# A graph kernel whose last propagation hop is made in three parts of its columns, with norm, attention step and masked maxima beside the sums

### What is the reference?

```python
# layer 0, three hops over the weighted edges
acc = emb = x
for _ in range(3):
    emb = segment_sum(edge_vals[:, None] * emb[edge_col], edge_row, num_segments=3125)
    acc = acc + emb
x = layernorm(x + acc / 4)

# layer 1, GAT with H = 4 heads of 32 features
Wh = x @ W.T + b
a_src = Wh @ att_src.T
a_dst = Wh @ att_dst.T
e = a_src[src] + a_dst[dst]
e = where(e > 0, e, 0.2 * e)
e = e - max(e)                 # one maximum over all edges and heads
exp_e = exp(e)
denom = segment_sum(exp_e, src)
alpha = exp_e / (denom[src] + 1e-16)
out = segment_sum(Wh[src][:, None, :] * alpha[:, :, None], dst)
```

### What does the change do?

The first two hops are made in two halves of their columns (chunks 0 to 3, then 4 to 7), so that the first half is copied out and transposed during the second. The third hop is made in three parts: chunk 0, chunks 1 and 2, chunks 3 to 7. After each row tile of a part, TensorE takes one step of the norm and of the linear step of the part before. The maxima are taken over the columns of one part at a time: 75 units (3 parts by 25 tiles) of 4 instructions, where there were 25 units of 4. Tiles of C now come by GpSimd's DMA queue, the 50 units of the first two parts through four small places beside the loads of A. The maxima of all tiles and heads are kept, and `a_src` is added once at the end. The sum of the last hop and the running sum is made by two products with the centring matrix and a quarter of it, in place of a VectorE instruction. The block boundary between the hops and the maxima goes away. GpSimd clears the spent semaphores in a later block. The core of the diff:

```diff
+HALF = NC // 2
+PARTS = ((0, 1), (1, 3), (3, NC))
...
+    WIDTH, WIDE = HALF * CHUNK, 5 * CHUNK
+    PLACES, WIDE_PLACES = 6, 3
+
+    def __init__(self):
+        self.halves = [(hop, half, t) for hop in range(HOPS - 1) for half in range(2) for t in range(NT)]
+        self.parts = []
+        for part, (lo, hi) in enumerate(PARTS):
+            at_once = self.WIDE // ((hi - lo) * CHUNK)
+            self.parts += [(part, t, min(at_once, NT - t)) for t in range(0, NT, at_once)]
+        self.all = len(self.halves) + len(self.parts)
...
+    SLOTS, SLOT = 4, 2 * CHUNK
+    SLOT_BASE = 6000
+    EARLY = 2 * NT
...
+        def own_bank(c):
+
+            return {0: 3, 1: 0, 2: 1, 3: 0, 4: 1, 5: 3, 6: 4, 7: 5}[c]
+
+        def shared_bank(c):
+            return 4 if c == 0 else 2
...
+                for n, (hop, half, t) in enumerate(loads.halves):
+                    slot, base, times = place(n)
+                    if n >= loads.PLACES:
+                        sp.wait_ge(s_used, n - loads.PLACES + 1)
+                    sp.dma_start(flat[:, base:base + loads.WIDTH],
+                                 st["AT"][t:t + 1, :, half * loads.WIDTH:(half + 1) * loads.WIDTH].rearrange("a p n -> p (a n)")).then_inc(s_loaded[slot], 16)
...
+                before = len(loads.halves)
+                for i, (part, t, count) in enumerate(loads.parts):
+                    slot, base, times = place(before + i)
+                    if i < loads.WIDE_PLACES:
+                        sp.wait_ge(s_used, before - 2 + i)
+                    else:
+                        sp.wait_ge(s_used, before + i - loads.WIDE_PLACES + 1)
+                    lo, hi = PARTS[part][0] * CHUNK, PARTS[part][1] * CHUNK
+                    sp.dma_start(flat[:, base:base + count * (hi - lo)].rearrange("p (a n) -> p a n", a=count),
+                                 st["AT"][t:t + count, :, lo:hi].rearrange("a p n -> p a n")).then_inc(s_loaded[slot], 16)
...
+                pool.wait_ge(s_used, len(loads.halves))
+                for u in range(len(PARTS) * NT):
+                    slot, to, times = counts_place(u)
+                    lo, hi = part_columns(part_of(u))
+                    t = u % NT
+                    if u == EARLY:
+                        pool.wait_ge(s_used, loads.all)
+                    if SLOTS <= u < EARLY:
+                        pool.wait_ge(s_best, (u - SLOTS + 1) * HEADS)
+                    elif u >= EARLY + loads.WIDE_PLACES:
+                        pool.wait_ge(s_best, (u - loads.WIDE_PLACES + 1) * HEADS)
+                    pool.dma_start(to, st["C"][t:t + 1, :, lo:hi].rearrange("a p n -> p (a n)")).then_inc(s_counts[slot], 16)
...
+                    for c in range(HALF):
+                        last = pe.matmul(ps[:, half * HALF + c, 0:CHUNK], tile(rows[hop], t), flat[:, base + c * CHUNK:base + (c + 1) * CHUNK],
+                                         start=t == 0, stop=t == NT - 1)
+                    last.then_inc(s_used, 1)
+                    if half == 1 and t == 1:
+                        for k in range(EARLY_GROUPS):
+                            turn(hop, k)
+                    elif half == 0 and t == 1 and hop:
+                        for k in range(EARLY_GROUPS, NG):
+                            turn(hop - 1, k)
...
+                def centre(c):
+                    pe.wait_ge(s_out, c + 1)
+                    bank = ps[:, own_bank(c), 0:CHUNK]
+                    pe.matmul(bank, st["centre"][:, :], chunk(xt, c), start=True, stop=False)
+                    pe.matmul(bank, st["centre_quarter"][:, :], chunk(et, c), start=False, stop=True).then_inc(s_centred, 1)
+
+                def vary(c):
+                    pe.wait_ge(s_squared, c + 1)
+                    pe.wait_ge(s_logged, c)
+                    if made[0]:
+                        pe.wait_ge(s_dst_in, made[0] - 1)
+                    pe.matmul(ps[:, shared_bank(c), 0:CHUNK], st["average"][:, :], chunk(squares, c), start=True, stop=True).then_inc(s_varied, 1)
+
+                def transform(c):
+                    pe.wait_ge(s_normed, c + 1)
+                    pe.matmul(ps[0:HD, own_bank(c), 0:CHUNK], wt[:, :], chunk(xt, c), start=True, stop=True).then_inc(s_wh, 1)
+
+                def spread_heads(c, pair, varied):
+                    if pair == 0:
+                        pe.wait_ge(s_wh_in, c + 1)
+                    pe.wait_ge(s_logged, varied)
+                    for h in (2 * pair, 2 * pair + 1):
+                        if made[0] >= 2:
+                            pe.wait_ge(s_dst_in, made[0] - 1)
+                        pe.matmul(ps[:, own_bank(c) if h % 2 else shared_bank(c), 0:CHUNK], att_wide[:, h, :], chunk(wh_t, c, HD),
+                                  start=True, stop=True).then_inc(s_dst, 1)
+                        made[0] += 1
+
+                def follow(part, s):
+
+                    lo, hi = PARTS[part]
+                    for c in range(lo, hi):
+                        at = s - (c - lo)
+                        if at in (3, 4):
+                            spread_heads(c, at - 3, min(lo + s - 1, hi))
+                        elif at == 2:
+                            transform(c)
+                        elif at == 1:
+                            vary(c)
+                        elif at == 0:
+                            if part and c == lo:
+                                pe.wait_ge(s_out, hi)
+                            centre(c)
...
+                    if part == 2 and first == 0:
+                        pe.wait_ge(s_dst_in, HEADS)
+                    for j in range(count):
+                        t = first + j
+                        for c in range(lo, hi):
+                            at = base + j * width + (c - lo) * CHUNK
+                            last = pe.matmul(ps[:, c, 0:CHUNK], tile(rows[HOPS - 1], t), flat[:, at:at + CHUNK], start=t == 0, stop=t == NT - 1)
+                        if j == count - 1:
+                            last.then_inc(s_used, 1)
+                        if part:
+                            follow(part - 1, t)
+                    if part == 0 and i == 0:
+                        for k in range(EARLY_GROUPS, NG):
+                            turn(HOPS - 2, k)
+                for s in range(PARTS[2][1] - PARTS[2][0] + 4):
...
+                def penalise(u):
+                    slot, tile_in, times = counts_place(u)
+                    act.wait_ge(s_counts[slot], 16 * (times + 1))
+                    act.activation(tile_in, tile_in, ACT.Relu, bias=st["big_col"][:, 0:1], scale=-BIG).then_inc(s_pen, 1)
...
+                def leaves(part):
+                    act.wait_ge(s_used, loads.until(part))
+                    if part == 0:
+                        act.wait_ge(s_added, HOPS - 1)
+                    for c in range(*PARTS[part]):
+                        act.copy(chunk(et, c), banks(st)[:, c, :]).then_inc(s_out, 1)
...
+                for part, ahead in enumerate((0, 22, 40)):
+                    while u < ahead:
+                        penalise(u)
+                        u += 1
+                    leaves(part)
+                    for s in range(PARTS[part][1] - PARTS[part][0] + 4):
+                        follow(part, s)
+                        if u < EARLY:
+                            penalise(u)
+                            u += 1
...
+                def scale(c):
+                    dve.wait_ge(s_rooted, c + 1)
+                    dve.tensor_tensor(chunk(xt, c), ps[:, own_bank(c), 0:CHUNK], chunk(roots, c), ALU.mult).then_inc(s_normed, 1)
+
+                scale(0)
+                scaled_behind = {21: 1, 22: 2, 41: 3, 42: 4, 43: 5, 44: 6, 45: 7}
+                for u in range(len(PARTS) * NT):
+                    part, t = divmod(u, NT)
+                    lo, hi = part_columns(part)
+                    slot, pen, times = counts_place(u)
+                    dve.wait_ge(s_pen, u + 1)
+                    for h in range(HEADS):
+                        if t == 0 and h % 2 == 0:
+                            dve.wait_ge(s_dst_in, PARTS[part][1] * HEADS)
+                        n = u * HEADS + h
+                        if n >= 2:
+                            dve.wait_ge(s_best, n - 1)
+                        dve.tensor_tensor_reduce(out=junk[:, n % 2, 0:hi - lo], in0=a_dst[:, h, lo:hi], in1=pen, scale=1.0, scalar=-3e38,
+                                                 op0=ALU.subtract, op1=ALU.max, accum_out=now[:, part, t * HEADS + h:t * HEADS + h + 1]).then_inc(s_best, 1)
+                    if u in scaled_behind:
+                        scale(scaled_behind[u])
...
-                def total(c):
-                    total(c)
...
+        gat = {"wh": wh, "a_src": a_src, "a_dst": a_dst, "now": now}
+        hops_and_maxima(nc, io, st, gat)
...
+                for part in range(1, len(PARTS)):
+                    link(dve.tensor_tensor(now[:, 0, :], now[:, 0, :], now[:, part, :], ALU.max))
```

(135 more changed lines are left out.)

210 lines of the change are left out of this document (67 added, 143 removed).

### What did one profiled run look like?

How to read it: one execution, slowest core, us unless ns; L and a number is a source line. 1 busy time by engine, 2 the same in 40 slices (tenths; PEclk the granted TensorE clock), 3 DMA queues, 4 the chain that set the end, 5 groups by cost and what they waited for, 6 DMA issues and landing times. The chain is left out here.

```text
span 5997.8 us, 67595 instructions
## 1 busy us (share of the span) xinstructions
PE 4317.3 (72%) x18070; PEld 2483.1 (41%) x18071; DVE 3707.6 (62%) x3902; ACT 1937.4 (32%) x3385; POOL 2989.5 (50%) x3009
## 2 busy tenths in 40 slices
PE   5988878994007777896767777667777776777676
PEld 3444434552002222354444444444454444444454
DVE  7988773006999999615555555555555565555556
ACT  0112230003238888512332331433333233323333
POOL 5777762000000000007777775577777737777772
PEclk9999999995559999998898988888889888888988
DMA  2355568872332111267788885588788737887882
GB/s 78 112 163 181 179 189 289 299 277 99 120 126 76 59 54 55 101 251 237 250 251 251 251 251 170 176 253 251 248 246 253 237 115 249 251 252 249 248 252 76
DMA packets 730402, 1158.48 MB, mean 193 GB/s; under 512 B 81546, under 2 KB 584766, under 8 KB 710196
## 3 DMA queue, kind: packets, MB, share of 16 engines
q1 hardware_dynamic: 625700, 937.07, 46.4%
q0 software_dynamic: 104592, 220.10, 14.2%
HBM read 751.00 MB, written 405.88 MB: 193 GB/s over the span
## 5 line engine op out<-in xcount | busy, mean ns | idle before, releaser
L1470 POOL DMA_INDIRECT gathered<-P,src_cols x2352 | 2228.1, 947 | 716.4 <-issue 690.1
L1592 DVE TENSOR_TENSOR_SCAN running<-pen_rows,running,ps 128x512 f32<-128x512 bf16 x1170 | 1434.1, 1267 | 1311.9 <-PE ps L1518 1287.5
L1644 ACT COPY run_rows<-ps 128x512 f32<-128x512 f32 x1176 | 630.9, 588 | 2051.9 <-PE ps L1481 2039.1
L1511 PE MATMUL ps<-span_counts,powers 128*128 128x448 f32 x2100 | 1012.7, 610 | 37.6 <-ACT powers L1624 17.5
L1518 PE MATMUL ps<-ident,gathered 128*128 128x128 f32 x2352 | 427.5, 311 | 792.6 <-DMA gathered<-P,src_cols 790.9
L1012 PE MATMUL ps<-gat_share,gat_message 128*32 128x400 f32 x1600 | 557.5, 502 | 501.0 <-ACT gat_message L954 501.0
L1518 PEld LDWEIGHTS ps<-ident,gathered 128*128 128x128 f32 x2352 | 299.0, 157 | 1163.1 <-DMA gathered<-P,src_cols 910.6
L1481 PE MATMUL ps<-ident,running 128*128 128x128 f32 x4704 | 738.2, 309 | 20.9 <-DVE running L1592 20.7
L319 POOL DMA_INDIRECT blocks_fetched<-unit_rows,step_block_index x496 | 637.0, 1284 | 210.5 <-issue 131.0
L1481 PEld LDWEIGHTS ps<-ident,running 128*128 128x128 f32 x4704 | 640.6, 161 | 31.8 <-issue 25.0
L1511 PEld LDWEIGHTS ps<-span_counts,powers 128*128 128x128 f32 x2100 | 421.0, 223 | 301.9 <-issue 261.2
(11 more groups left out here) (293 smaller groups left out, 4730.3 us busy)
## 6 DMA issues: line engine op xcount, KB each, us to landing
extremes<-run_rows SPq DMA_DIRECT2D x588, 512.0 KB, 5.0
pen_rows<-pens SPq DMA_DIRECT2D x294, 512.0 KB
ring<-A_blocks SPq DMA_DIRECT2D x75, 1600.0 KB, 7.5
span_counts<-C SPq DMA_DIRECT2D x525, 224.0 KB, 4.7
ring<-C SPq DMA_DIRECT2D x50, 1600.0 KB, 6.7
C<-stage_c SPq DMA_DIRECT2D x25, 1600.0 KB, 7.6
A_blocks<-stage_a SPq DMA_DIRECT2D x25, 1600.0 KB
ring<-C SPq DMA_DIRECT2D x25, 1562.5 KB, 6.6
```

What stands on the lines that cost most here:

```text
L1470: pool.indirect_dma_start(out=got[:, step % GU, q, :], out_offset=None, in_=st["P"], in_offset=bass.IndirectOffsetOnAxis(ap=st["src_cols"] ...
L1511: last = pe.matmul(ps[:, SUM + i, 0:SPAN], powers[:, u % 2, i, :], counts[:, u, :], start=start, stop=isinstance(turn, int) and turn == TU ...
L1592: last = dve.tensor_tensor_scan(run[:, u % 2, i, :], pen[:, half, i, u % 2 * EI:(u % 2 + 1) * EI], ps[:, IN + u % 2, :], start, ALU.add, op)
L1644: act.copy(rows[:, u, :, i, :], ps[:, BACK + 2 * (u % 2) + i, :].rearrange("p (q f) -> p q f", f=FEAT)).then_inc(s_rows.sem, 1)
```

### What were the times without the change?

| what | value |
|---|---|
| median of three executions | 6000.53 us |
| the profiled execution, its own time | 5999.65 us |
| its span in the trace | 5997.8 us |
| PE (TensorE products) busy | 4317.3 us, 72% |
| DVE (VectorE) busy | 3707.6 us, 62% |
| ACT (ScalarE) busy | 1937.4 us, 32% |
| POOL (GpSimd) busy | 2989.5 us, 50% |
| mean TensorE clock granted | 0.894 of full speed |

### Faster or slower?

Change in run time: -1.3%.

The changed kernel takes 5923.09 us (median of four executions, 5920.57 to 5924.13); the kernel before takes 5999.76 us. The ratio is 0.9872 with a 95% interval of 0.986 to 0.9884: 77 us, or 1.3%, faster. The forecast was 5872 us with a range up to 5922, so the direction was met and the size was not. The profiled execution has a span of 5922.1 us.

What follows compares the result with a forecast made beforehand. VectorE was taken to set the end once the maxima start: 28 + 326 + 40 + 5 (scalings) + 25 = 424 us, 120 us under 544, with 10 us more from hop boundaries, giving 5872 us; 5842 to 5922 8 times in 10.

Steps and rivals of the forecast that it cites:

- the stretch from the hop's first product to the last maximum: Third hop through masked maxima: 544 us before, forecast 424 us after, 120 us less.
- First maximum 28 us behind the start of the hop: Start of third hop: 25 products take 17 us, one chunk's norm, linear step and head copies some 11 us.
- 326 us of columns and 40 us for 300 instructions: VectorE's maxima: 312,500 columns at 1.04 ns make 326 us; costs beyond columns, paid 300 times, taken as 40 us.
- the two bounds that the prediction took: Cost per maximum beyond its columns: 0.085 us by the pitch, 0.24 us if nothing overlaps; 25 to 72 us in all.
- 25 us of waits: VectorE's maxima: waits from the second part's copy, scalings at part ends, last part's chain and small count loads, 25 us.
- ends about when VectorE needs it: Last part of third hop: its fifth-chunk chain finishes about when VectorE needs it; counted within 25 us of waits.
- 10 us from the hop boundaries: First two hops: the halves hide most of two hop boundaries, about 5 us each, 10 us more gained.
- Nothing later changes: Behind the last maximum: nothing later should change.
- The rival: Maxima: GpSimd's 75 count loads make every unit wait 2 us or more, 150 us, about 6020 us; slower given 0.03.

### Why was the prediction right in its direction and 51 us too fast?

**What made the kernel faster.** The masked maxima, which are VectorE's alone, begin 32.6 us behind the start of the last hop, beside TensorE's sums, instead of 170.2 us (1385.3 less 1215.1), behind them. That is the main cause of the measured 77 us, shown by the run that holds all maxima back until the last head copy and keeps every other part of the change (the small count loads then come behind the sums too): it took 6013.8 us against 5923.1 us. So the overlap is worth 91 us, and without it the change (narrower instructions, side products among the sums, hops in halves) makes the kernel 14 us slower than it was. The prediction named this mechanism.

**Where the 51 us went, term by term.** The prediction summed the stretch from the hop's first product to the last maximum to 424 us; it took 472. It set this against 544 us before, counted from 1217.75; the hop had begun at 1215.06, so 547 us was right, and with it the forecast would have been 3 us further off. Its terms come to a gain of 130 us, which leads to 5870.5 us and not quite to its 5872. The spans of the two traces differ by 76 us.

- *First maximum 28 us behind the start of the hop.* It was 32.6. The products and their side work took 18.5 us, not 17, and one chunk's chain, from the copy at 1229.6 to the first maximum at 1243.8, took 14 us, not 11. In it TensorE's side products take turns with row tiles of the second part.
- *326 us of columns and 40 us for 300 instructions.* Together 350.5 us, so an instruction costs 0.08 us beyond its columns, the lower of the two bounds that the prediction took (0.085 and 0.24 us). This term was 15 us too dear. It was chosen in the middle though the pitch of back-to-back maxima had been read as 3.34 us.
- *25 us of waits: the step that failed.* VectorE's waits were 85 us, 60 more than forecast: 23 us about the end of the first part (chiefly 12.3, 6.5 and 2.7), and 62 us, each ended by a penalty of ScalarE, in the last ten units of the second part. The prediction said that the chain of the last part's five chunks "ends about when VectorE needs it". In fact 88.7 us lay between the end of the sums (1386.1) and the first wide maximum (1474.8), and VectorE had ten units left for it, 40 us of work with the scalings. It had even run dry at 1373.1, 13 us before the sums ended, because the penalty of the first of these ten stands behind the copy of the last part's sums. So 102 us had to be filled with 40, and 62 stayed empty. What held the chain up was the order in ScalarE's program. One penalty stood at the end of each step of the chain, and each scaling stood behind a unit of maxima that needed that penalty. So every step had TensorE, ScalarE and a VectorE unit in series: 11 to 12 us. With the penalties of six units moved ahead of the chain, and the scalings behind the last units, the steps fell to between 4.7 and 8.5 us and the kernel to 5899.2 us. Behind the chain, VectorE waited for 13.7 us of source products whose results it didn't need: with three wide penalties placed before them the maxima ended another 12.7 us sooner. Ahead of it, TensorE had waited 9.9 us for the second part's copy, which ScalarE made only behind the penalty of unit 21; with unit 17 instead the sums ended 5 us sooner. All three orders together gave 5877.3 us, and VectorE's waits were 43 us. Even then they aren't the 25 us of the prediction: that this time comes near 5872 us is in part luck, as the maxima took 15 us less than forecast.
- *10 us from the hop boundaries.* It was 3.9.
- *Nothing later changes.* The rest behind the maxima took 3 us more.

**The rival.** The prediction's way to a slower kernel was that the small count loads from GpSimd's queue starve VectorE. They do cost something: with 46 of the 50 small ones left out the kernel took 5909.3 us, 13.8 us less. Of VectorE's 85 us of waits 11 went with them, 5 us of it in the first wait of the last chain, since the sums ended sooner. The waits in the later steps of that chain stayed as they were to 0.1 us. So the loads have a part in the 60 us, 11 of them, while the three orders together took off 42 us with all loads in place. A profile row that names ScalarE's penalty as what ended a wait can be read either way, since in many rows the penalty itself waits for a load; only the run without loads parted the two.

The Trainium skill, Perfetto Trace Analysis, section Optimizing Scalar/DVE Operations, states about 60 ns of data-access overhead for a VectorE instruction on SBUF, and that the profiled latency is about twice that because the write half overlaps with the next instruction. The trace shows the same pattern with 80 ns: a 400-column maximum lasts 570 ns, and the next one starts 496 ns after it, of which 416 are its columns at 1.04 ns each. By that page's figure the cost beyond the columns would have been, as an estimate, 300 times 0.06, 18 us; it measured 24.5 us.

### What carries over to other kernels?

When work is moved beside other work, the gain is set by the chain that has to be complete before the last piece can start. Walk that chain in each engine's program order, and count every instruction of another job that stands in it, above all on the engine that serves both jobs. Making an overlapped consumer cheaper should gain nothing up to the point where it runs dry; no run here tests that. Moving a few instructions of ScalarE and VectorE in their programs gave 40 to 46 us.

### What did the runs show of the hardware?

The small loads of GpSimd's queue (128 rows of 1.6 or 3.2 KB) took longer to land beside the adjacency loads than with nothing beside them. The rows give the count of loads, the size of one in units of 1024 bytes, and the median time from issue to landing. First the kernel with the maxima held back, from 1425 to 1475 us, where the sums are done and no adjacency load runs:

```profile
ring<-C POOLq DMA_DIRECT2D x21, 200.0 KB, 2.7
ring<-C POOLq DMA_DIRECT2D x4, 400.0 KB, 3.4
```

Then the changed kernel, from 1246 to 1290 us and from 1320 to 1380 us, at DMA shares of 0.88 and 0.96:

```profile
ring<-C POOLq DMA_DIRECT2D x21, 200.0 KB, 4.2
...
ring<-C POOLq DMA_DIRECT2D x15, 400.0 KB, 6.1
```

So a small load took 1.6 times and a larger one 1.8 times as long. The DMA engines moved 301 GB/s at a share of 0.82 in the sums of the changed kernel. The Trainium skill, DMA: Bandwidth & Descriptors, section Anatomy of one DMA — SWDGE (gpsimd) path, gives 2.0 us and the bytes at 436 GB/s for such a load. That is 2.5 us for one of 204,800 bytes as an estimate from the page, near the 2.7 us of the undisturbed loads and well under the 4.2 us of the disturbed ones.

TensorE's granted clock was 0.97 in the sums of the changed kernel, 0.62 in the chain with gaps of 2 to 6 us between products, and 0.79 in the same chain with the gaps mostly closed. That looks as if the clock followed the gaps, but the kernel before has the opposite. In its norm (first row) TensorE had gaps and the full clock; in its head products (second row), which take 32 rows of input and not 128, it was busy without a gap and the clock was about half:

```profile
core 0: us, PE busy (x) PEld busy (x) DVE busy (x) ACT busy (x) POOL busy (x), PEclk, DMA share, GB/s
1350.00:1369.00 19.00, 14.25 (x32) 4.93 (x32) 7.93 (x16) 11.52 (x24) 0.00 (x0) 1.00 0.00 0
...
1379.00:1405.00 26.00, 26.00 (x41) 12.97 (x40) 6.84 (x4) 10.40 (x23) 0.00 (x0) 0.51 0.18 64
```

The source products, 32 rows of input again, ran at 0.50 in the changed kernel too. So gaps alone don't explain the clock, and whether it is the small products that lower it wasn't tested. A pair of records, which is one 400-column product, took 0.83 us at the level of 2.4 GHz (granted clock 1.00) and 1.54 us at 1.2 GHz (0.50), so a chain at the lower level is longer by its products too. The Trainium skill, TensorE: Matmul & The Clock Gate, section What's actually happening, states the two levels and that the idle state is the throttled one. The changed kernel's rows agree: from 1475 to 1683 us TensorE did nothing and the clock stood at 0.50.
